# A sixth DMA addition in the mixers' sum: plane 5 onto plane 7, and two planes left for the matrix engine

## The chip, the core and the metric

One core of a Trainium2 chip. TensorE (PE) multiplies matrices; VectorE (DVE), ScalarE (ACT) and GpSimd (POOL) work on rows of 128 partitions; SyncE (SP) issues most DMAs, POOL the adding ones. The metric is the device time of one execution in microseconds (us). The kernel before took 647.63 us as the median of three runs, 646.95 to 648.19.

## What is computed

The input is x, 8 sequences (here called batches) of 1024 rows of 256 numbers. For every batch:

- `u = layernorm(x)`; four mixers each make `sigmoid(u Wg + bg) * tanh(u Wv + bv)` and a decay `0.001 + 0.998 sigmoid(u Wd + bd)`, and scan `h_t = a_t h_(t-1) + x_t` along the 1024 rows; a router picks the two best mixers of each row, and their h, weighted by a softmax of two, are summed
- `x = x + layernorm(sum)`
- then one of eight experts per batch, picked by the mean over the rows, computes a hidden layer of 64 with relu and goes back to 256; its result, gated, is added after a layernorm in the same manner.

## The kernel before

The rows of the state h lie transposed: four mixers times two halves of the 256 columns make eight planes of 128 partitions by 1024 elements, `hid[:, p]`. Plane p belongs to mixer p // 2 and half p % 2. PE makes each plane in 6 banks of 512 columns (gate, decay and value, two chunks each), 48 banks to a batch, six f16 matmuls of 512 columns to a bank, into three PSUM banks in rotation. ACT empties each bank (`evacuate`). DVE multiplies gate and value (`multiply`), scans (`scan`), and multiplies the scanned plane with the mixer's weights (`weigh`). The last batch is cut in two halves of rows and has 16 pieces of half the length.

**The sum over mixers.** The weighted planes of one half must be added up and turned back into rows. Five of the six additions are DMAs that add one plane onto the plane two above: `add_plane(bt, p)` adds plane p onto p + 2, for p from 0 to 4. Each needs plane p + 2 weighed and the addition onto plane p landed. What is then left, planes 5, 6 and 7 (`TURNED`), PE turns by matmuls with an identity, eight of 128x128 to a plane, into `ps_tok`, where they add up.

**Three batches at once.** `run(bt, nx, pv)` works on batch bt, finishes the batch before it (pv), and prepares the next one (nx). So the planes of pv are turned while PE makes the first planes of bt (before its bank 6). From `ps_tok` DVE takes moments (`a_moments`), POOL a power (`power("a")`, the reciprocal root), DVE the residual sum (`residual`) and its moments (`t_moments`); ACT normalises (`normalise_t`), PE turns the rows (`turn_u`) and the router and the expert follow (`route`, `down`, `up`, `y_moments`, `scale_normed_rows`, `finish`).

**What sets the order.** Nothing is planned at run time: each engine has a list written out by hand in its block's `run_first`, `run` and `last`, with positions as bank numbers (`if i == 24: turn_u(pv)`) or as a sequence of calls (DVE). Semaphores release across engines: `plane_added[p]`, `plane_turned`, `weighed`, `main_read` and others. A wait stops everything behind it on its engine. SP is one queue too: in `run` it loads x of nx, the expert, transposes x by DMA (`move_x`), loads the residual rows, writes and reloads the weights of nx (`save_comb`, `load_comb`: a write to DRAM, its landing awaited, then four broadcasts of 512 KB), stores the rows of pv, and waits for `plane_turned`.

Lines to follow in the profile: L1425 the bank matmuls, L1439 the turned planes, L1404 the turned weights, L1376 `turn_u`; L523 the adding DMAs; L871 to L879 moments, L996 `multiply`, L977 `scan`, L989 `weigh`, L886 the shift that waits for a power, L1009 `residual`, L1086 `finish`; L630 and L636 `evacuate`, L690 and L713 ACT's row scalings, L604 `shares`, L960 `weights_of`, L967 `copy_weights`; L312, L326 and L366 SP's loads of x and of the weights, and its store.

Of the kernel before, what the change touches and what calls it, by code (L numbers as in the profile page):

```python
# [51 lines left out]
def mixer_kernel(nc, x, Wg, bg, Wv, bv, Wd, bd, gate_W, ln_g, ln_b, bn_g, bn_b, bn_mean, bn_var,  # L52
# [9 lines left out]
    TURNED = (5, 6, 7)  # L62
# [21 lines left out]
    with ExitStack() as ctx:  # L84
# [114 lines left out]
        plane_added = [sem(f"plane_added{p}") for p in range(5)]  # L199
# [110 lines left out]
        def _(sp):  # L310
# [167 lines left out]
        def _(pool):  # L478
# [58 lines left out]
            def run_first(bt, nx):  # L537
# [6 lines left out]
                add_plane(bt, 4)  # L544

            def run(bt, nx, pv):
# [8 lines left out]
                add_plane(bt, 4)  # L555

            def last(bt, pv):
# [7 lines left out]
                power("y", y_root_in, y_root, pv)  # L565
                add_rows(pv, 0)
                power("a", a_root_in, a_root, bt, 0)
                add_plane(bt, 0, 1)
                power("t", t_root_in, t_root, bt, 0)
                add_rows(pv, 1)  # L570
                add_plane(bt, 1, 1)
                power("a", a_root_in, a_root, bt, 1)
# [8 lines left out]
        def _(act):  # L581
# [186 lines left out]
            def run(bt, nx, pv):  # L768
                for i, bank in enumerate(banks(bt)):
# [7 lines left out]
                    if i == 25:  # L777
                        normalise_x(nx, (0, 1))
                    if i == 27:
# [3 lines left out]
                        router_sigmoids(pv)  # L783
                    if i == 28:
                        high_rows_x(nx, 1)
                    if i == 29:
                        hidden_part(pv, 0)
                    if i == 31:
# [16 lines left out]
            def last(bt, pv):  # L805
                for i, bank in enumerate(banks(bt)):
                    if i == 15:
                        normalise_t(pv, tiles(0))
                        normalise_t(pv, tiles(1))
                    if i == 16:  # L810
                        high_u(pv, 0)
                        high_u(pv, 1)
                    if i == 18:
                        router_sigmoids(pv)
                    if i == 25:
                        hidden_part(pv, 0)
                        hidden_part(pv, 1)
                        copy_high_h(pv, 0)
                    if i == 27:
                        high_h(pv, 0)  # L820
                    if i == 28:
                        copy_high_h(pv, 1)
                        high_h(pv, 1)
# [842 lines left out]
```

## Time and profile before

| | |
|---|---|
| median of 3 runs | 647.63 us (646.95 to 648.19) |
| the profiled execution | 648.25 us, its span 646.5 us |
| PE busy | 616.0 us, 95% of the span |
| DVE busy | 570.3 us, 88% |
| ACT busy | 460.1 us, 71% |
| POOL busy | 110.4 us, 17% |
| mean granted clock of TensorE | 0.982 |
| the 42 adding DMAs of planes | 512 KB or 256 KB each, issued by POOL |

Busy times come from the first part of the profile's page. A timeline row gives the start, the length of the row and, in brackets, how long the engine had been idle before it and what ended that. A row of several instructions (x8) is merged, and its length is that of all of them.

### The profile page before, as it was taken

How to read it: one execution, taken by the hardware profiler on the slowest of the kernel's cores; microseconds unless marked ns; L12 is line 12 of the kernel's file. 1: busy time of each engine (PE TensorE's matmuls, PEld its weight loads, DVE VectorE, ACT ScalarE, POOL GpSimd, SP SyncE). 2: the span in 40 equal slices, each digit the busy share in tenths (PEclk: the TensorE clock that was granted, in tenths of full speed). 3: DMA queues.
4: the chain of work that ended last, by engine and by line, in shares of the span. 5: the costliest groups of instructions: out<-in, count | busy, mean ns of one | idle time of the engine just before them, and what ended most of it. 6: DMA issues, size and time to landing. Idle time of an engine off the chain costs nothing. (4 is left out here: it accounts for less than half of the span.)

```text
span 646.5 us, 9471 instructions
## 1 busy us (share of the span) xinstructions
PE 616.0 (95%) x3310; PEld 310.2 (48%) x3310; DVE 570.3 (88%) x1084; ACT 460.1 (71%) x793; POOL 110.4 (17%) x113
## 2 busy tenths in 40 slices
PE   8999999999999999999999999999999999899873
PEld 5444454544544554544544554444544554544531
DVE  6898969998889989998899988998899988889766
ACT  4758657978589576978589576886589676777414
POOL 2110103002120203102120212112120112113111
PEclk9999999999999999999999999999999999899787
DMA  8942862185704666094713666075632765332213
GB/s 224 234 132 40 182 169 102 27 182 100 251 10 82 152 135 200 13 195 84 235 42 77 145 129 218 13 163 99 193 102 48 161 132 163 78 81 51 49 41 102
DMA packets 76504, 78.15 MB, mean 121 GB/s; under 512 B 36724, under 2 KB 66728, under 8 KB 76456
## 3 DMA queue, kind: packets, MB, share of 16 engines
q1 hardware_dynamic: 70120, 56.31, 30.7%
q0 software_dynamic: 6336, 21.24, 18.0%
q8 instruction: 26, 0.43, 0.3%
q14 instruction: 22, 0.18, 0.1%
HBM read 38.85 MB, written 8.53 MB: 73 GB/s over the span
## 5 line engine op out<-in xcount | busy, mean ns | idle before, releaser
L1425 PE MATMUL ps_main<-xh,w_hi 128*128 128x512 f16 x768 | 291.5, 380 | 4.1 <-ACT decay_s L630 2.3
L1425 PE MATMUL ps_main<-xl,w_hi 128*128 128x512 f16 x768 | 291.0, 379 | 0.0
L1425 PE MATMUL ps_main<-xh,w_lo 128*128 128x512 f16 x768 | 291.0, 379 | 0.0
L977 DVE TENSOR_TENSOR_SCAN hid<-decay_s,hid 128x1024 f32<-128x1024 f32 (+1 forms) x64 | 137.9, 2155 | 3.2 <-DVE hid L996 0.5
L630 ACT ACTIVATE hid<-ps_main,vecs 128x512 f32<-128x512 f32 x128 | 88.9, 695 | 53.2 <-PE ps_main L1425 52.4
L1425 PEld LDWEIGHTS ps_main<-xh,w_hi 128*128 128x128 f16 x768 | 75.5, 98 | 106.4 <-ACT decay_s L630 11.6
L1425 PEld LDWEIGHTS ps_main<-xl,w_hi 128*128 128x128 f16 x768 | 75.1, 98 | 90.7
L630 ACT ACTIVATE decay_s<-ps_main,vecs 128x512 f32<-128x512 f32 x128 | 88.8, 694 | 39.3 <-PE ps_main L1425 39.0
L630 ACT ACTIVATE gate_s<-ps_main,vecs 128x512 f32<-128x512 f32 x128 | 88.3, 690 | 39.7 <-PE ps_main L1425 38.8
L1425 PEld LDWEIGHTS ps_main<-xh,w_lo 128*128 128x128 f16 x768 | 75.1, 98 | 78.1
L996 DVE TENSOR_TENSOR hid<-gate_s,hid 128x1024 f32<-128x1024 f32 (+1 forms) x72 | 78.9, 1099 | 6.4 <-ACT hid L630 5.9
L523 POOL DMA_DIRECT2D hid<-hid x42 | 37.4, 891 | 251.3 <-DVE hid L989 167.9
L989 DVE TENSOR_TENSOR hid<-hid,comb_all 128x1024 f32<-128x1024 f32 (+1 forms) x72 | 79.1, 1102 | 1.0
L636 ACT ACTIVATE decay_s<-decay_s 128x1024 f32<-128x1024 f32 (+1 forms) x72 | 69.4, 964 | 0.0
L871 DVE BATCH_NORM_STATS2 stats_a<-ps_aux 128x6 f32<-128x256 f32 x64 | 22.1, 418 | 15.6 <-PE ps_aux L1439 15.6
L499 POOL TENSOR_TENSOR root_a<-root_in_a,neg_half 128x8 f32<-128x8 f32 (+1 forms) x9 | 19.1, 2127 | 95.8 <-DVE root_in_a L879 95.8
L690 ACT ACTIVATE normed<-resid,shift_t,root_t 128x256 f32<-128x256 f32 x60 | 31.0, 590 | 3.8 <-DVE shift_t L886 3.8
L643 ACT ACTIVATE u_split<-ps_aux 128x512 f16<-128x512 f32 x32 | 18.6, 594 | 17.7 <-PE ps_aux L1465 16.7
L690 ACT ACTIVATE x_in<-x_in,shift_x,root_x 128x256 f32<-128x256 f32 x56 | 29.4, 621 | 0.0
L713 ACT ACTIVATE normed<-ps_aux,shift_y,root_y 128x256 f32<-128x256 f32 x48 | 25.0, 585 | 4.2 <-DVE shift_y L1079 4.2
L1439 PE MATMUL ps_aux<-ident,hid 128*128 128x128 f32 x204 | 26.6, 291 | 1.3 <-ACT x_in L713 1.1
L499 POOL TENSOR_TENSOR root_x<-root_in_x,neg_half 128x8 f32<-128x8 f32 (+1 forms) x9 | 20.1, 2234 | 42.3 <-DVE root_in_x L879 42.3
(156 smaller groups left out, 597.4 us busy)
## 6 DMA issues: line engine op xcount, KB each, us to landing
hid<-hid POOLq DMA_DIRECT2D x35, 512.0 KB, 5.2
comb_all<-comb_dram SPq DMA_DIRECT2D x32, 512.0 KB, 5.7
x_in<-in_L_attn_x SPq DMA_DIRECT2D x16, 512.0 KB, 10.3
resid<-in_L_attn_x SPq DMA_DIRECT2D x8, 1024.0 KB, 6.1
out<-resid SPq DMA_DIRECT2D x7, 1024.0 KB, 9.2
hid<-hid POOLq DMA_DIRECT2D x7, 256.0 KB, 3.3
expert<-experts SPq DMA_DIRECT2D x8, 192.5 KB, 2.2
w_stage<-in_L_attn_Wg SPq DMA_DIRECT2D x4, 256.0 KB, 4.0
```

The lines of the kernel that those rows point to most:

```text
L499: pool.tensor_tensor(root[key][:, span(c)], root_in[key][:, span(c)], neg_half[:, span(c)], ALU.pow).then_inc(rooted, units(c))
L523: pool.dma_start(hid[:, p + KT, tokens(c)], hid[:, p, tokens(c)], accum_op=ALU.add).then_inc(plane_added[p], 16)
L630: act.activation(dst, ps_main[:, i % BANKS], ACT.Tanh if kind == VALUE else ACT.Sigmoid, bias=vecs[:, col:col + 1], scale=Q_W).then_inc(ma ...
L636: act.activation(d, d, ACT.Copy, bias=0.001, scale=0.998).then_inc(decay_ready, 1)
L690: ins = act.activation(out[:, t], rows[:, t], ACT.Identity, bias=shift[key][:, t:t + 1], scale=root[key][:, t:t + 1])
L713: act.activation(rows[:, t], ps_tok[:, t], ACT.Identity, bias=shift["y"][:, t:t + 1], scale=root["y"][:, t:t + 1]).then_inc(y_normed, 1)
L871: ins = dve.bn_stats(out=stats[key][:, t], in_=rows(t))
L977: dve.tensor_tensor_scan(states(pc), staged(decay_s, pc, pc.c), states(pc), start, ALU.mult, ALU.add).then_inc(scanned, 1)
L989: dve.tensor_tensor(src, src, comb_all[:, m, tokens(pc.c)], ALU.mult).then_inc(weighed, 1)
L996: dve.tensor_tensor(v, staged(gate_s, pc, pc.c), v, ALU.mult).then_inc(input_ready, 1)
L1425: ins = pe.matmul(ps_main[:, i % BANKS], w[:, 3 * m + kind, k, half * P:(half + 1) * P], v[:, bt.par, span(c), k], start=(n == 0), stop=(n ...
L1439: ins = pe.matmul(ps_tok[:, t, k * P:(k + 1) * P], hid[:, p, tile(t)], ident[:], is_transpose=True, start=(p == (LATE_TURNED if c else TUR ...
```

## The change

A sixth addition: `add_plane(bt, 5)` adds plane 5 onto plane 7 after plane 7 is weighed. PE turns two planes (6 and 7) of a full batch instead of three; the last batch, cut in halves, keeps its three (`CUT_TURNED`) and six (`LATE_TURNED`). The turning moves from bank 6 to bank 8 in `run` and stays at bank 5 in `last`; plane 7 now waits for `plane_added[5]`. SP waits for `plane_turned` first, then stores pv, loads x for the batch after nx, and only then writes and reloads nx's weights, all four of them behind the wait. DVE begins `run` with `multiply` and `scan` of plane 0, and `a_moments` comes behind them, so that `residual` follows `a_moments` directly. Several positions in `run` and `last` of ACT, DVE and PE move.

```diff
-    TURNED = (5, 6, 7)
+    TURNED = (6, 7)
+    CUT_TURNED = (5, 6, 7)
...
 SP  def run(bt, nx, pv):
-                load_next_x(bt, nx)
                 load_expert(pv)
+                load_resid(bt)
                 move_x(nx)
-                load_resid(bt)
+                sp.wait_ge(plane_turned, len(TURNED) * (bt.n + 1))
+                store(pv)
+                if nx.n + 1 < B:
+                    load_next_x(nx, Batch(nx.n + 1, bt.par, False))
                 load_weights(bt, nx)
-                store(pv)
-                sp.wait_ge(plane_turned, len(TURNED) * (bt.n + 1))
...
 POOL  run_first, run
                 add_plane(bt, 4)
+                add_plane(bt, 5)
...
 ACT  run
                     if i == 44:
                         scale_normed_rows(pv, nx, (0, 1))
-                    if i == 45:
+                        scale_normed_rows(pv, nx, (2, 3))
+                        scale_normed_rows(pv, nx, (4, 5))
                         shares(nx)
-                        scale_normed_rows(pv, nx, (2, 3))
-                    if i == 46:
-                        scale_normed_rows(pv, nx, (4, 5))
...
 DVE  run
-                a_moments(pv)
                 multiply(bt, pcs[0])
                 scan(bt, pcs[0])
+                a_moments(pv)
                 residual(pv)
                 t_moments(pv)
                 x_moments(nx)
                 scale_t(pv)
                 multiply(bt, pcs[1])
+                multiply(bt, pcs[2])
                 weigh(bt, pcs[0])
-                scale_x(nx)
                 scan(bt, pcs[1])
                 weigh(bt, pcs[1])
-                multiply(bt, pcs[2])
                 scan(bt, pcs[2])
+                scale_x(nx)
+                route_logits(pv)
                 multiply(bt, pcs[3])
-                route_logits(pv)
...
-                weigh(bt, pcs[5])
                 scale_y(pv)
                 multiply(bt, pcs[6])
+                scan(bt, pcs[6])
                 weights_of(nx)
-                scan(bt, pcs[6])
+                copy_weights(nx, False)
+                weigh(bt, pcs[5])
                 weigh(bt, pcs[6])
-                copy_weights(nx, False)
                 multiply(bt, pcs[7])
                 scan(bt, pcs[7])
                 weigh(bt, pcs[7])
                 finish(pv)
...
 DVE  last
+                multiply(bt, pcs[4])
                 scan(bt, pcs[3])
                 weigh(bt, pcs[3])
+                multiply(bt, pcs[5])
                 route_logits(pv)
-                multiply(bt, pcs[4])
-                multiply(bt, pcs[5])
...
 PE  turn_plane
-                if p < (4 if c else 7):
+                if p < (4 if c else 7 if pv.cut else 8):
                     pe.wait_ge(plane_added[p - KT], 16 * (pv.n + (c or 0)) + 16)
...
 PE  run
-                    if i == 6:
-                        turn_planes(pv, (5, 6, 7))
+                    if i == 8:
+                        turn_planes(pv, TURNED)
                     if i == 24:
                         turn_u(pv)
-                    if i == 26:
+                    if i == 25:
                         route(pv)
                     if i == 30:
                         down(pv)
-                    if i == 38:
+                    if i == 39:
                         up(pv)
-                    if i == 39:
                         gates(nx)
 PE  last
                     if i == 5:
-                        turn_planes(pv, (5, 6, 7))
-                    if i == 17:
+                        turn_planes(pv, TURNED)
+                    if i == 18:
                         turn_u(pv)
```

Positions that move besides, each within its list: in `run` of ACT `normalise_x` (0, 1) from 25 to 24, `router_sigmoids` 27 to 29, the second `hidden_part` 31 to 33; in `last` of ACT the second half of `normalise_t` from 15 to 16, `router_sigmoids` 18 to 20, `hidden_part` 25 to 24, the previous batch's rows from 35, 38 and 40 to 36 and 37, `normalise_first_t` from 47 to 46; in `last` of PE `down` 24 to 25, `up` 31 to 30, the first turned planes of the last batch 39 to 38.

## Rows read from the trace of the kernel before

**Rows 1.** Stretches: length, busy PE, PEld, DVE, ACT, POOL; the sum is of six laps

```profile
458.06:530.90 72.84, 72.46 (x397) 36.37 (x396) 67.65 (x122) 56.88 (x98) 12.77 (x9) 1.00 0.49 126
sum 440.91, PE 436.64 PEld 216.46 DVE 405.06 ACT 339.10 POOL 76.63; mean PE 72.77 PEld 36.08 DVE 67.51 ACT 56.52 POOL 12.77
```

**Rows 2.** Timeline of PE: bank 6 of the first lap; a turning, bank 6 behind it

```profile
92.61 0.38 PE L1425 MATMUL ps_main<-xh,w_hi 128*128 128x512 f16 x1
...
162.94 2.78 PE L1439 MATMUL ps_aux<-ident,hid 128*128 128x128 f32 x24
165.56 0.38 PE L1425 MATMUL ps_main<-xh,w_hi 128*128 128x512 f16 x1
```

**Rows 3.** Timeline of DVE behind the turning, in run

```profile
165.76 2.75 DVE L871 BATCH_NORM_STATS2 stats_a<-ps_aux 128x6 f32<-128x256 f32 x8 [1.26 <-PE ps_aux L1439]
...
173.05 0.14 DVE L886 SCALAR_TENSOR_TENSOR shift_a<-moments_a,root_a 128x8 f32<-128x8 f32 x1
```

**Rows 4.** Timeline of POOL: the same power in run and in last

```profile
169.76 2.50 POOL L499 TENSOR_TENSOR root_a<-root_in_a,neg_half 128x8 f32<-128x8 f32 x1 [11.70 <-DVE root_in_a L879]
...
536.64 1.67 POOL L499 TENSOR_TENSOR root_a<-root_in_a,neg_half 128x8 f32<-128x8 f32 x1 [10.53 <-DVE root_in_a L879]
```

**Rows 5.** Timeline of DVE behind the turning, in last

```profile
532.82 2.75 DVE L871 BATCH_NORM_STATS2 stats_a<-ps_aux 128x6 f32<-128x256 f32 x8 [0.28 <-PE ps_aux L1439]
...
538.34 0.17 DVE L886 SCALAR_TENSOR_TENSOR shift_a<-moments_a,root_a 128x8 f32<-128x8 f32 x1 [1.85 <-POOL root_a L499]
...
545.24 0.69 DVE L996 TENSOR_TENSOR hid<-gate_s,hid 128x512 f32<-128x512 f32 x1
```

**Rows 6.** Timeline of DVE, second lap: x moments, then the shift that ACT awaits

```profile
180.73 2.71 DVE L871 BATCH_NORM_STATS2 stats_x<-x_in 128x6 f32<-128x256 f32 x8 [0.73 <-DMA x_in<-in_L_attn_x]
...
184.29 0.17 DVE L886 SCALAR_TENSOR_TENSOR shift_t<-moments_t,root_t 128x8 f32<-128x8 f32 x1
```

**Rows 7.** Timeline of PE: bank 22 of the first lap and of the second

```profile
113.33 0.38 PE L1425 MATMUL ps_main<-xh,w_hi 128*128 128x512 f16 x1
...
187.20 0.39 PE L1425 MATMUL ps_main<-xh,w_hi 128*128 128x512 f16 x1 [0.76 <-ACT decay_s L630]
```

**Rows 8.** Timeline of DVE at a batch's end

```profile
152.95 0.22 DVE L960 TENSOR_TENSOR comb<-share,chosen 128x32 f32<-128x32 f32 x1 [0.73 <-ACT share L604]
...
155.38 1.22 DVE L989 TENSOR_TENSOR hid<-hid,comb_all 128x1024 f32<-128x1024 f32 x1
...
157.42 1.23 DVE L996 TENSOR_TENSOR hid<-gate_s,hid 128x1024 f32<-128x1024 f32 x1 [0.63 <-ACT hid L630]
...
162.22 2.28 DVE L1086 TENSOR_TENSOR resid<-normed,resid 128x2048 f32<-128x2048 f32 x1
```

**Rows 9.** Timeline of ACT at a batch's end: one pair of scaled rows

```profile
151.20 1.02 ACT L713 ACTIVATE normed<-ps_aux,shift_y,root_y 128x256 f32<-128x256 f32 x2 [0.70 <-DVE shift_y L1079]
```

**Rows 10.** Timeline of PE: bank 0 of the second lap's batch

```profile
154.84 0.38 PE L1425 MATMUL ps_main<-xh,w_hi 128*128 128x512 f16 x1
```

**Rows 11.** An adding DMA's issue, and landings of three (issued 157.2, 83.4, 347.1)

```profile
157.21 0.86 POOL L523 DMA_DIRECT2D hid<-hid  x1 [4.93 <-DVE hid L989]
...
DMA to landing us min/median/max: 5.5/5.5/5.5
...
DMA to landing us min/median/max: 5.2/5.2/5.2
...
DMA to landing us min/median/max: 4.6/4.6/4.6
```

**Rows 12.** SP's loads of x behind the turning, and their landings

```profile
167.65 3.71 SPq L312 DMA_DIRECT2D x_in<-in_L_attn_x  x2
...
DMA to landing us min/median/max: 10.2/11.1/12.1
```

**Rows 13.** Timeline of the last batch: PE behind bank 16, DVE's route

```profile
551.82 3.48 PE L1376 MATMUL ps_aux<-ident,normed 128*128 128x128 f32 x16 [3.49 <-ACT normed L690]
...
558.71 0.17 DVE L1030 TENSOR_TENSOR r<-ps_misc,br_all 128x8 f32<-128x8 f32 x1 [2.23 <-PE ps_misc L1490]
```

More of the change, by code:

```diff
@@ L198, in mixer_kernel @@
         weighed = sem("weighed")
-        plane_added = [sem(f"plane_added{p}") for p in range(5)]
+        plane_added = [sem(f"plane_added{p}") for p in range(6)]
         add_go = sem("add_go")
@@ L555, in run @@
                 add_plane(bt, 4)
+                add_plane(bt, 5)
             def last(bt, pv):
@@ L565, in last @@
                 power("y", y_root_in, y_root, pv)
+                power("a", a_root_in, a_root, bt, 0)
                 add_rows(pv, 0)
-                power("a", a_root_in, a_root, bt, 0)
                 add_plane(bt, 0, 1)
-                power("t", t_root_in, t_root, bt, 0)
                 add_rows(pv, 1)
                 add_plane(bt, 1, 1)
+                power("t", t_root_in, t_root, bt, 0)
                 power("a", a_root_in, a_root, bt, 1)
@@ L776, in run @@
                         high_u(pv, 1)
-                    if i == 25:
+                    if i == 24:
                         normalise_x(nx, (0, 1))
@@ L786, in run @@
                     if i == 29:
+                        router_sigmoids(pv)
                         hidden_part(pv, 0)
-                    if i == 31:
+                    if i == 33:
                         hidden_part(pv, 1)
@@ L999, in a_moments @@
             def a_moments(pv, c=None):
-                dve.wait_ge(plane_turned, len(TURNED) * (pv.n + 1) + (len(LATE_TURNED) if c else 0))
+                if pv.cut:
+                    dve.wait_ge(plane_turned, len(TURNED) * pv.n + len(CUT_TURNED) + (len(LATE_TURNED) if c else 0))
+                else:
+                    dve.wait_ge(plane_turned, len(TURNED) * (pv.n + 1))
                 moments_of("a", lambda t: ps_tok[:, t], chunk_linker(a_link, STAT_LINKS, pv, c), a_root_in, pv, c)
@@ L1279, in last @@
             def last(bt, pv):
+                pcs = pieces(bt)
                 a_moments(pv)
                 residual(pv)
-                pcs = pieces(bt)
                 t_moments(pv)
@@ L1290, in last @@
                 multiply(bt, pcs[2])
+                weigh(bt, pcs[1])
                 multiply(bt, pcs[3])
-                weigh(bt, pcs[1])
                 scan(bt, pcs[2])
                 weigh(bt, pcs[2])
+                multiply(bt, pcs[4])
                 scan(bt, pcs[3])
                 weigh(bt, pcs[3])
+                multiply(bt, pcs[5])
                 route_logits(pv)
-                multiply(bt, pcs[4])
-                multiply(bt, pcs[5])
                 low_u(pv)
@@ L1309, in last @@
                 weigh(bt, pcs[6])
+                multiply(bt, pcs[7])
                 join_h(pv, 1)
-                multiply(bt, pcs[7])
                 low_h_late(pv, 0)
@@ L1317, in last @@
                 multiply(bt, pcs[8])
+                multiply(bt, pcs[9])
                 scan(bt, pcs[8])
-                multiply(bt, pcs[9])
-                multiply(bt, pcs[10])
                 scale_y(pv)
@@ L1323, in last @@
                 scan(bt, pcs[9])
+                multiply(bt, pcs[10])
                 weigh(bt, pcs[9])
@@ L1334, in last @@
                 scan(bt, pcs[12])
+                scale_t(bt, 0)
                 multiply(bt, pcs[13])
-                scale_t(bt, 0)
+                scan(bt, pcs[13])
+                multiply(bt, pcs[14])
                 weigh(bt, pcs[12])
-                multiply(bt, pcs[14])
-                scan(bt, pcs[13])
                 scan(bt, pcs[14])
@@ L1435, in turn_plane @@
                 pe.wait_ge(weighed, PLANES * pv.n + PLANES * (c or 0) + p + 1)
-                if p < (4 if c else 7):
+                if p < (4 if c else 7 if pv.cut else 8):
                     pe.wait_ge(plane_added[p - KT], 16 * (pv.n + (c or 0)) + 16)
+                turned_first = (LATE_TURNED if c else CUT_TURNED if pv.cut else TURNED)[0]
                 for t in tiles(c):
                     ins = pe.matmul(ps_tok[:, t, k * P:(k + 1) * P], hid[:, p, tile(t)], ident[:],
-                                    is_transpose=True, start=(p == (LATE_TURNED if c else TURNED)[0] and t % 2 == 0), stop=(m == M - 1),
+                                    is_transpose=True, start=(p == turned_first and t % 2 == 0), stop=(m == M - 1),
                                     skip_group_check=True)
@@ L1620, in last @@
                         route(pv)
-                    if i == 24:
+                    if i == 25:
                         down(pv)
-                    if i == 31:
+                    if i == 30:
                         up(pv)
-                    if i == 39:
+                    if i == 38:
                         turn_first_planes(bt)
```

28 lines of the change are left out of this document (14 added, 14 removed).

## The prediction

> **What bounds the kernel now.** I read the page's busy shares first (PE 95%, DVE 88%), then busy times per stretch, cut where PE turns the planes. A lap from turning to turning is one batch, and PE is busy in 436.6 of six laps' 440.9 us [rows 1]: a PE lap nearly without holes. The first five laps take 440.91 - 72.84 = 368.07, 73.61 each. The first alone, from the bank behind one turning to that behind the next, is 165.56 - 92.61 = 72.95 [rows 2]. So PE sets the pace, but DVE has 67.5 us of work in the same lap [rows 1], and the waits between them decide: PE's one large hole in the second lap comes behind ACT [rows 7], because x landed 0.73 late for DVE [rows 6]. The chain of waits shows only the cut batch's tail, so the laps are read from the timelines.
>
> I follow three points of a lap: R, where PE goes on behind the turned planes; bank 22, the first bank that needs ACT to be through the first half of `normalise_t`; and bank 0 of the next batch. Before, in the first lap: R 92.61, bank 22 at 113.33, bank 0 at 154.84, R 165.56 [rows 2, 7, 10]. R to bank 22 is 16 banks in 20.72, 1.295 a bank.
>
> **Removed: eight turned matmuls a batch.** 24 take 165.56 - 162.94 = 2.62, so 0.109 each and 0.87 for a plane [rows 2]. Seven batches make 6.1 us, if PE alone set the pace.
>
> **Moved: a_moments behind multiply and scan of plane 0.** Before, both fill the time in which POOL makes root_a: `stats_a` to `shift_a` is 173.05 - 165.76 = 7.29 [rows 3]. In `last`, where nothing stands between, it is 5.52, with 1.85 of waiting for POOL [rows 5]. After, the wait is in every lap: DVE idles 1.85 there, while the two moved pieces fill the idle time in front of `stats_a` instead (1.26 before) [rows 3]. The bound below is no wait; above, POOL's 2.50 of `run` instead of 1.67 [rows 4], a wait of 2.7. I take 1.85, since DVE idles beside POOL in the new order as in `last`. The Trainium skill ("SBUF — State Buffer", section "Who interferes with whom") says that a DVE instruction with two inputs in SBUF and a GpSimd instruction that reads SBUF hold each other up; by it the 2.50 would be the price of the multiply beside it, the new place would have the short one, and the sum would stay at the lap below rather than 0.85 above.
>
> **R to bank 22.** `stats_a` starts R + 0.20 (165.76 against 165.56) [rows 2, 3]. To `shift_a` 5.52, on to the end of `t_moments` 545.24 - 538.34 = 6.90 [rows 5], x moments 184.29 - 180.73 = 3.56 [rows 6]: `scale_t` at R + 16.18. From there to bank 22 it is 187.20 - 184.29 = 2.91 where PE waits for it [rows 6, 7]. So bank 22 starts no earlier than R + 19.09. PE needs only 14 banks now, since R lies behind bank 7 instead of bank 5: 14 x 1.295 = 18.13. A new hole of 0.96 a lap, larger than the 0.87 that is saved.
>
> **Moved: SP's loads.** Before, x went behind three weight broadcasts and a store and landed 10.2 and 12.1 after issue [rows 12]. Then 3.5 MB were through some 15 us behind R; after, only the 1 MB store is ahead of 1 MB of x. I estimate x, by that pace and with a start-up, at about R + 10 and need it at R + 12.6, so its waits go (0.73 in the second lap [rows 6]). Plane 0's weights come behind x, written and reloaded; by the same pace at about R + 16, needed by `weigh` at about R + 18.6. Hidden, with 2 us of cover; each us beyond that costs DVE one. `load_resid` ahead of `move_x` lies in an empty stretch of SP's queue: nothing.
>
> **Bank 22 to bank 0.** Before 154.84 - 113.33 = 41.51 [rows 7, 10]. In the new list ACT scales three pairs of rows before it empties bank 44 (1.02 a pair [rows 9]) and `shares` stands behind them. PE has three PSUM banks, so bank 47 waits for bank 44 emptied: about 0.6 of hole (between nothing and 1.0, one pair). `route` one bank sooner meets its sums some 0.15 early; the spread of ACT's work at banks 29 to 33 may give 0.3 back. 41.96.
>
> **Bank 0 to R.** ACT has but one pair left behind bank 46, so it empties bank 47 at about 1.4 behind bank 0's start, and `multiply` of plane 7 starts at 1.45 (2.58 before, with a wait of 0.63 [rows 8, 10]). Multiply, scan and weigh of plane 7: 162.22 - 157.42 = 4.80 [rows 8]. Then the new DMA: POOL issues 157.21 - 156.60 = 0.61 behind the `weigh` that ended at 155.38 + 1.22 [rows 8, 11]. Landings of such adds are 4.6 alone, 5.2 behind a neighbour still in flight, 5.5 beside a weight broadcast [rows 11]; the broadcasts now wait, the addition before it may still run: 4.9. Plane 7's eight matmuls 0.87. Sum 1.45 + 4.80 + 0.61 + 4.9 + 0.87 = 12.63 (12.3 to 12.95). PE alone needs 8 x 1.295 + 1.75 = 12.1: so PE waits half a us for the addition. Behind the waiting matmul stand all of PE's banks; DVE, with `finish`, multiply and scan, waits for the same. The Trainium skill ("DMA: Bandwidth & Descriptors", section "Queues, rings and completion order") has each DMA engine take turns between queue rows, packet by packet. The trace's 5.5 beside a broadcast against 4.6 alone agrees [rows 11]; by it alone, without the addition before it in flight, 4.6 would stand and a lap be 0.3 shorter.
>
> **The lap, and the sum.** 19.09 + 41.96 + 12.63 = 73.68 against 73.61. What the plane saves goes into the three holes. For the whole run: the first R comes at 92.61 + 2.59 - 0.87 = 94.33, its next bank 0 at 155.38 against 154.84: +0.54. Five laps +0.07 each: +0.35. In `last` the turning stays at bank 5, so PE stands until the addition lands: `stats_a` comes 12.83 behind bank 0, before 532.82 - (154.84 + 368.07) = 9.91: +2.92. PE idles about 3 us there; where it idled 3.49, the 16 matmuls behind it took 3.48 in place of 1.75 [rows 13], so up to 0.87 more on the eight of plane 7; half: +0.45. Then `last`'s new lists: two multiplies fill DVE's wait of 2.23 for the route [rows 13], `route` is one bank sooner behind `turn_u`, `normalise_first_t` comes one bank sooner, and PE reaches the end of its banks about 1.0 sooner from `stats_a`, the turned rows of the last half 2.6 sooner: -2.6 (-1 to -3.5). Sum +1.66. The profiled execution's 648.25 (span 646.5 and 1.75 around it) becomes 649.9; it is 0.62 above the median, so 649.3 in the measure of the runs.
>
> **Rivals.**
> (A) PE keeps its plane: `scale_t` and the addition are in time, because POOL's power or the landing is shorter in the new place. For it: DVE is busy for 67.5 of a lap's 73.5 [rows 1], and x no longer comes late. Against: the sums above, which leave 0.96 and 0.5 short. It decides at bank 22: with `scale_t` at R + 15.2 or earlier the hole is gone. The lap is then about 72.1, five laps -7.5; with the first lap without its hole (-0.45), `last` at +0.3 and the rest: about 640. With only one hole gone, about 644. This is the other side.
> (B) The additions' chain sets the lap: plane 7's addition lands late (a us later, beside plane 4's addition, or the weights for plane 0 held up behind x), a lap of 74.7, five laps +5.5: about 655. For it: POOL issues planes 3, 4 and 5 within 6 us. Against: 5.2 for the third of such a row before [rows 11].
> (C) No effect: everything is given back exactly, within 0.2%: 647.6. That PE does not turn fewer matmuls is excluded by the list.
>
> **How the numbers follow.** Forecast 0.45, its own range 646.5 to 652.5 (laps 73.4 to 74.1, `last` -1 to -3.5); A 0.30; B 0.15; C 0.10. From no change a measurement can tell about 0.2%, 1.3 us. Faster: A's 0.30 and 0.05 of the forecast, 0.35; same: C's 0.10 and 0.13 of the forecast, 0.23; slower: 0.42. The range takes in the half of A where one hole is left and most of B: 641.5 to 654.
>
> **What would show it.** Right: 148 turned matmuls at L1439, 56 fewer than before; `shift_a` idle 1.8 behind POOL in every lap; a hole of about 1 at bank 22 behind ACT; L1439 waiting for the DMA about 0.5 in `run` and 3 in `last`; no wait for x. Wrong: laps of 72 without holes, or a wait of `weigh` for the weights' broadcast.

## The result, and the profile after

The changed kernel takes **649.53 us** (median of 20 runs, 647.11 to 652.27), the kernel before on the same chip 646.46 (20 runs, 644.12 to 648.19): a ratio of **1.0045, 95% interval 1.0033 to 1.0057**. It is slower by 3.1 us. Run again, the same kernel gave 1.0061 (1.0042 to 1.0081). (The ratios here and below are not the quotients of two medians, and differ a little from them.)

The two profiled executions don't show this sum (their spans are 645.8 after and 646.5 before), and one has to know why before reading them: that of after has a span of 645.8 and took 647.59, near its fastest run, at a mean granted clock of 0.987 (the second one of the same kernel: span 648.5, clock 0.982); that of before took 648.25, above its own median, with long waits for x in its laps. So the laps are compared stage by stage, and the totals by the medians.

From the page of after, busy shares (its first part) and two lines of the DMA issues (count, size, median us from issue to landing):

```profile
PE 608.7 (94%) x3254; PEld 301.9 (47%) x3254; DVE 570.1 (88%) x1084; ACT 460.2 (71%) x793; POOL 111.0 (17%) x120
...
hid<-hid POOLq DMA_DIRECT2D x42, 512.0 KB, 4.6
...
x_in<-in_L_attn_x SPq DMA_DIRECT2D x16, 512.0 KB, 6.6
```

From the costliest groups of PE, the turned planes (busy us, mean ns of one | idle before, and for what):

```profile
L1446 PE MATMUL ps_aux<-ident,hid 128*128 128x128 f32 x148 | 20.0, 283 | 5.1 <-DMA hid<-hid 4.1 <-ACT x_in L718 0.5
```

The change did what it says: 148 turned tiles instead of 204, 7 us less of PE, seven more adding DMAs. Their median landing is 4.6 (4.6 to 5.5 in [rows 11]), that of x 6.6 (10.2 to 12.1 in [rows 12]). PE has less work and the kernel is slower, so PE now stands where it didn't before. The waits (us in total, times, longest) say at what:

```profile
DVE shift_a L889 <- POOL root_a L502: 15.0, 9, 1.9
...
DVE stats_a L874 <- PE ps_aux L1446: 8.2, 8, 5.1
...
PE ps_main L1431 <- ACT decay_s L635: 4.8, 6, 0.8
...
PEld ps_misc L1410 <- DVE comb L963: 4.5, 6, 0.9
...
PE ps_aux L1446 <- DMA hid<-hid: 4.1, 3, 2.3
```

`shift_a` waits for its power in all nine places (15.0 us); PE waits for ACT once a lap, six times 0.8 (bank 22), and at the turning of the weights (L1410) six times. The wait of the turned planes for the addition is one of 0.35 in the first lap and two in `last`. PE's timeline of the second lap, from its bank 0 on:

```profile
156.49 0.38 PE L1431 MATMUL ps_main<-xh,w_hi 128*128 128x512 f16 x1
...
166.85 2.14 PE L1446 MATMUL ps_aux<-ident,hid 128*128 128x128 f32 x16
...
168.82 0.38 PE L1431 MATMUL ps_main<-xh,w_hi 128*128 128x512 f16 x1
...
187.93 0.39 PE L1431 MATMUL ps_main<-xh,w_hi 128*128 128x512 f16 x1 [0.81 <-ACT decay_s L635]
...
194.00 1.03 PE L1497 MATMUL ps_misc<-wr_mul,u_sums 128*128 128x8 f32 x8 [0.27 <-ACT u_split L648]
...
228.64 0.29 PE L1410 MATMUL ps_misc<-ident,comb 128*32 128x128 f32 x1 [0.18 <-DVE comb L963]
...
242.53 0.38 PE L1431 MATMUL ps_main<-xh,w_hi 128*128 128x512 f16 x1
```

R (PE going on behind the turned planes) is at 168.82 and 242.53: a lap of 73.71. The bank of 187.93 starts 0.96 later than its place in PE's row of banks would have it (the bracket counts 0.81 from the end of the matmul before); this is the hole of [rows 7], now in every lap. DVE and POOL behind R show its cause:

```profile
169.03 2.75 DVE L874 BATCH_NORM_STATS2 stats_a<-ps_aux 128x6 f32<-128x256 f32 x8 [0.23 <-PE ps_aux L1446]
...
172.85 1.67 POOL L502 TENSOR_TENSOR root_a<-root_in_a,neg_half 128x8 f32<-128x8 f32 x1 [8.69 <-DVE root_in_a L882]
...
174.54 0.17 DVE L889 SCALAR_TENSOR_TENSOR shift_a<-moments_a,root_a 128x8 f32<-128x8 f32 x1 [1.85 <-POOL root_a L502]
...
185.02 0.17 DVE L889 SCALAR_TENSOR_TENSOR shift_t<-moments_t,root_t 128x8 f32<-128x8 f32 x1
```

DVE waits only 0.23 for the turned planes (1.26 in [rows 3]) but 1.85 for the power, and `scale_t` stands at 185.02, R + 16.20. POOL's power is the short one of [rows 4], 1.67. In `last` the turning is at bank 5, and both planes wait for their additions:

```profile
533.59 1.06 PE L1446 MATMUL ps_aux<-ident,hid 128*128 128x128 f32 x8 [1.51 <-DMA hid<-hid]
536.93 1.94 PE L1446 MATMUL ps_aux<-ident,hid 128*128 128x128 f32 x8 [2.28 <-DMA hid<-hid]
538.66 0.63 PE L1431 MATMUL ps_main<-xh,w_hi 128*128 128x512 f16 x1
```

Behind the idle 2.28 eight tiles take 1.94 instead of 1.06 and a bank matmul 0.63 instead of 0.38: PE is at the lower of its two clocks, 1.2 instead of 2.4 GHz (the granted clock is 0.52 from 537 to 540, and 1.00 in the 3 us behind that).

### The profile page after: what moved, and what is told of

The parts are those of the page before. It is cut to its first block, busy times and chain, and to the rows that moved or that the text cites. A ratio compares the mean times of both kernels' runs of the same rounds, so it can differ in the third digit from the quotient of the medians.

```text
span 645.8 us, 9374 instructions
## 1 busy us (share of the span) xinstructions
PE 608.7 (94%) x3254; PEld 301.9 (47%) x3254; DVE 570.1 (88%) x1084; ACT 460.2 (71%) x793; POOL 111.0 (17%) x120
## 4 chain that ended last, share of the span: by engine, by line
PE 35%; DVE 32%; ACT 20%; issue 8%; POOL 2%; DMA 2%; DVEq 0%; ACTq 0%; POOLq 0%; SPq 0%
PE ps_main L1431 28%; DVE hid L980 5%; ACT normed L695 4%; DVE resid L1015 4%; DVE stats_a L874 3%; DVE stats_t L874 3%; DVE stats_x L874 3%; ACT x_in L695 3%; PE ps_aux L1446 3%; ACT hid L635 3%; DVE stats_y L874 2%; ACT u_split L648 2%; DVE hid L999 2%; POOL root_a L502 2%; ACT gate_s L635 2%
## 5 line engine op out<-in xcount | busy, mean ns | idle before, releaser
L526 POOL DMA_DIRECT2D hid<-hid x49 | 44.4, 908 | 276.1 <-DVE hid L992 186.8
L502 POOL TENSOR_TENSOR root_a<-root_in_a,neg_half 128x8 f32<-128x8 f32 (+1 forms) x9 | 14.0, 1561 | 83.9 <-DVE root_in_a L882 83.9
L1015 DVE SCALAR_TENSOR_TENSOR resid<-ps_aux,root_a,resid 128x256 f32<-128x256 f32 x64 | 25.9, 477 | 0.0
L502 POOL TENSOR_TENSOR root_y<-root_in_y,neg_half 128x8 f32<-128x8 f32 (+1 forms) x9 | 14.0, 1552 | 67.6 <-DVE root_in_y L882 67.6
```

The source lines that it names most:

```text
L502: pool.tensor_tensor(root[key][:, span(c)], root_in[key][:, span(c)], neg_half[:, span(c)], ALU.pow).then_inc(rooted, units(c))
L526: pool.dma_start(hid[:, p + KT, tokens(c)], hid[:, p, tokens(c)], accum_op=ALU.add).then_inc(plane_added[p], 16)
L1015: ins = dve.scalar_tensor_tensor(t_rows(pv)[:, t], ps_tok[:, t], root["a"][:, t:t + 1], t_rows(pv)[:, t], ALU.mult, ALU.add)
```

## The experiments

Times are medians; each ratio is against the kernel before on the same chip. A lap is measured from `stats_a` to `stats_a`. In five laps it is, in us: before 72.95, 73.92, 73.21, 73.23, 74.76; after 73.67, 73.71, 73.90, 73.73, 73.94.

**1. The same kernel once more** (no edit).

> The changed kernel unedited, for a second trace and the spread of its clock. Theory (the saved plane is given back in holes of every lap, and the last batch's wait for the addition costs 3 to 4 us): ratio 1.003 to 1.006 to the kernel before, laps of 73.7 to 73.9 again, and a half-clock stretch behind the last batch's wait in nearly every run. Rival (the loss is the last batches' granted clock alone, chance from run to run): the laps differ between this trace and the first one, and the ratio follows the mean clock, 1.000 at 0.987.

650.33 us, ratio 1.0061 (1.0042 to 1.0081). Its laps are those of after within 0.08, its last stretch too (`stats_a` 74.54 behind the one before); all of the 2.7 us between the two spans lie behind 538.9, in the cut batch's tail, where the granted clock differs: 0.97 from 537 to 590 in the one, 0.91 in the other. So the laps repeat, and the loss in them is not chance: the rival is out, and the theory held as far as two traces tell. In both traces the clock falls behind the last batch's wait (0.52 and 0.50 from 537 to 540). The start of the run scatters too: the first R, 95.16 and 95.45 here, reaches from 94.42 to 96.49 in the runs below whose lists are the same up to it.

**2. SP's new order alone**, in the kernel before: x behind the turned planes and ahead of the weights, nothing else. (`run_first`, too, now loads x, behind `move_x`.)

```diff
 SP  run, in the kernel before
-                load_next_x(bt, nx)
                 load_expert(pv)
+                load_resid(bt)
                 move_x(nx)
-                load_resid(bt)
-                load_weights(bt, nx)
-                store(pv)
                 sp.wait_ge(plane_turned, ...)
+                store(pv)
+                load_next_x(nx, ...)
+                load_weights(bt, nx)
```

> The kernel before with SP's new order alone: wait for the turned planes, store, load x, then write and reload the weights. Theory: the waits for x (4.5 us in four laps of the trace before) go, and with them PE's holes of 0.9 and 1.7 at bank 22; 2 to 3 us faster than before, ratio 0.995 to 0.998. Rival (the weights for plane 0, now behind x, come too late for weigh of plane 0): DVE waits there in every lap, 0.5 to 2 us each, ratio 1.002 to 1.015.

644.49, ratio 0.9971 (0.9955 to 0.9986): 1.8 us faster than before, a little less than the theory's 2 to 3. Its laps are 72.91, 73.10, 73.21, 72.93 and 72.95, without a wait for x in any. So the kernel before lost some 1.8 us to SP's order in the median run, by the traces to late x; the five laps of its profiled execution lost 3.0 (368.07 against 365.10).

**3. The change without the sixth addition**: five additions and three turned planes on the new lists.

```diff
-    TURNED = (6, 7)
+    TURNED = (5, 6, 7)
 POOL  run_first, run
-                add_plane(bt, 5)
```

> The changed kernel with five additions as before: PE turns planes 5, 6 and 7, at bank 8, everything else in the changed order. It tells the addition from the reordering. Theory: PE turns 0.87 more a lap and waits for no addition; bank 0 to R becomes 8 x 1.295 + 2.62 = 12.98 where the changed kernel has some 12.9, so a lap of 73.7 to 74.0 as with six; in the last batch stats_a comes about 3 us sooner, so 2 to 4 us faster than the changed kernel in total: ratio 0.998 to 1.001. Rival (the addition itself is worth its 0.87 a lap): 5 us slower than the changed kernel, ratio 1.010 to 1.014.

648.73, ratio 1.0034 (1.0020 to 1.0048), laps 74.28 to 74.57. Theory and rival both missed: without the addition a lap is longer than the theory's 73.7 to 74.0, and in total the kernel is neither 2 to 4 us faster than the changed one nor 5 slower, but 0.8 faster, since the last `stats_a` comes 71.24 behind the one before instead of 74.59. DVE's `stats_a` of experiment 2, two laps apart by 73.10, and of this one, apart by 74.28:

```profile
165.72 2.75 DVE L873 BATCH_NORM_STATS2 stats_a<-ps_aux 128x6 f32<-128x256 f32 x8 [1.26 <-PE ps_aux L1441]
...
238.82 1.42 DVE L873 BATCH_NORM_STATS2 stats_a<-ps_aux 128x6 f32<-128x256 f32 x4 [1.25 <-PE ps_aux L1441]
```

```profile
169.60 2.75 DVE L872 BATCH_NORM_STATS2 stats_a<-ps_aux 128x6 f32<-128x256 f32 x8 [0.87 <-PE ps_aux L1444]
...
243.88 2.75 DVE L872 BATCH_NORM_STATS2 stats_a<-ps_aux 128x6 f32<-128x256 f32 x8 [0.87 <-PE ps_aux L1444]
```

The new lists, which make room for the sixth addition, cost 1.3 us a lap (6.8 in five laps, 371.9 against 365.1); the addition gives back 0.55 to 0.63 of that (74.28 to 73.71 in the second lap).

**4. The old order on DVE under the sixth addition.**

```diff
 DVE  run
+                a_moments(pv)
                 multiply(bt, pcs[0])
                 scan(bt, pcs[0])
-                a_moments(pv)
                 residual(pv)
```

> The changed kernel with the statistics of the mixers' sum put back at the head of VectorE's list in the laps, ahead of plane 0's product and scan, so that these two lie in root_a's wait as they did before. Theory (the sixth addition and the turning behind it come 3.5 us too late for that place): root_a's wait gone, but stats_a waits 3.5 to 4 us in each lap, residual and scale_t 1.6 us later, laps 75 to 75.5, time 656 to 659. Rival (TensorE sets the lap and VectorE has the slack): laps 73.7, time 649 to 651.

659.93, ratio 1.0221 (1.0198 to 1.0243), laps 75.22 to 75.48. The theory held, but for a time 0.9 us above its range. So with the turning at this late place `a_moments` had to move. DVE and POOL in its second lap:

```profile
171.16 2.75 DVE L874 BATCH_NORM_STATS2 stats_a<-ps_aux 128x6 f32<-128x256 f32 x8 [4.15 <-PE ps_aux L1446]
...
178.45 0.14 DVE L889 SCALAR_TENSOR_TENSOR shift_a<-moments_a,root_a 128x8 f32<-128x8 f32 x1
```

```profile
175.16 2.50 POOL L502 TENSOR_TENSOR root_a<-root_in_a,neg_half 128x8 f32<-128x8 f32 x1 [8.89 <-DVE root_in_a L882]
```

`shift_a` no longer waits, but DVE idles 4.15 for the turned planes. The power beside a multiply is 2.50 again, the value of [rows 4] in `run`, against 1.67 in the new place.

**5. `scale_t` earlier**: the hole at bank 22 by itself.

```diff
 DVE  run
                 t_moments(pv)
-                x_moments(nx)
-                scale_t(pv)
                 multiply(bt, pcs[1])
                 multiply(bt, pcs[2])
+                scale_t(pv)
+                x_moments(nx)
                 weigh(bt, pcs[0])
```

> The changed kernel with scale_t two products earlier, ahead of the mean and variance of x instead of behind them. Theory (the hole of 0.96 us at bank 22 in every lap is the price of scale_t's place in the new list, and TensorE sets the lap): scale_t about 0.9 us earlier, the hole at bank 22 gone or under 0.2, laps near 73.0, time 645 to 646.5. Rival (VectorE's list has no slack from R on, so that the time comes back in a later hole, at the turning of the weights): hole gone, laps still 73.6 to 73.8, time 649 to 650.

644.58, ratio 0.9989 (0.9974 to 1.0004), laps 73.00 to 73.30. The theory held: by medians 5 us less than the changed kernel for a swap of two calls, by the two profiled spans 3.8 (642.0 against 645.8), of which 3.3 lie in the five laps (365.6 against 368.95).

```profile
168.22 2.08 DVE L874 BATCH_NORM_STATS2 stats_a<-ps_aux 128x6 f32<-128x256 f32 x6 [0.27 <-PE ps_aux L1446]
...
183.42 0.17 DVE L889 SCALAR_TENSOR_TENSOR shift_t<-moments_t,root_t 128x8 f32<-128x8 f32 x1 [0.31 <-POOL root_t L502]
```

`shift_t` now comes 15.20 behind `stats_a`, not 15.99 as in after, and DVE waits 0.31 for POOL's power there, so it is as early as the power allows; PE no longer waits for ACT at bank 22.

**6. The same swap without the sixth addition** (the edits of 3 and 5 together).

> The changed kernel with scale_t's move and without the sixth addition anywhere: five additions and three turned planes, on the change's other lists. Theory (with the hole at bank 22 gone TensorE sets the lap, so that the eight more turned tiles cost their full 0.87 us): laps 73.8 to 74.0, time 646 to 647. Rival (VectorE's chain from R to R sets the lap and TensorE's 0.87 lie in its slack): laps 73.0 to 73.3, time 642 to 643.5, and then the sixth addition is worth nothing.

645.84, ratio 0.9996 (0.9983 to 1.0010), laps 73.63 to 73.91. Laps and time come out just below the theory's ranges, far from the rival's: with the hole gone the sixth addition is worth 0.6 a lap (0.56 to 0.66), not the whole 0.87 of a plane. That is what it is worth with the hole, too (3). PE's rows show where 0.2 to 0.3 stay. From the first turned tile to the next bank, 24 tiles take 2.62 here, as in [rows 2]; 16 take 1.97 in after (166.85 to 168.82), where two thirds of 2.62 would be 1.75.

**7. The turning of `last` at bank 8** instead of 5, as in `run`.

```diff
 PE  last
-                    if i == 5:
+                    if i == 8:
                         turn_planes(pv, TURNED)
```

> The changed kernel with one edit: in the last batch PE turns the planes of the batch before at bank 8 instead of bank 5. Theory: the addition's landing sets stats_a there, so stats_a starts at the same time within 0.3 us, but PE makes three banks (3.9 us) in what was a wait of 3.8 us, no half-clock stretch follows, and PE is no longer what the last batch waits for behind it; 2 to 4 us faster than the changed kernel, ratio to the kernel before 0.998 to 1.001. Rival (the last batch is bound by DVE from stats_a on, and PE's wait there is idle time without a price): within 1 us of the changed kernel, ratio 1.003 to 1.006.

650.04, ratio 1.0060 (1.0039 to 1.0081): nothing gained, as the rival had it. The waits for the additions go and `stats_a` comes 73.71 behind the one before instead of 74.59. But then PE, whose banks are used up earlier in its list, stands longer for the normalised rows, and works at the lower clock behind that wait:

```profile
534.97 2.20 PE L1446 MATMUL ps_aux<-ident,hid 128*128 128x128 f32 x16
...
556.76 3.37 PE L1382 MATMUL ps_aux<-ident,normed 128*128 128x128 f32 x16 [6.64 <-ACT normed L695]
```

In after this wait is 2.21. Three banks moved ahead of the turning are three banks missing behind it.

**8. No sixth addition where `last` would wait for it.**

```diff
 POOL  run
+                if bt.n < B - 2:
                     add_plane(bt, 5)
 PE  last
-                        turn_planes(pv, TURNED)
+                        turn_planes(pv, CUT_TURNED)
```

(and the counts that ACT, DVE and SP wait for)

> The changed kernel with the sixth addition left out once, for the batch whose planes are turned in the last stretch: three planes are turned there. Theory (the sixth addition's landing costs the last stretch its 3.3 us): stats_a of the last stretch 71 to 71.5 us behind the one before instead of 74.5, the laps unchanged at 73.7, time 646.5 to 647.5. Rival (the last stretch is paced by VectorE's list to its end, and the earlier start is lost again in waits for banks): stats_a as early, the time within 1 us of the changed kernel's, 649 to 650.

645.29, ratio 1.0006 (0.9987 to 1.0026): by medians 4 us less than the changed kernel, by the ratios 0.4%, 2.5 us. `stats_a` of the last stretch comes 71.23 behind the one before, the laps are as they were:

```profile
465.51 2.75 DVE L877 BATCH_NORM_STATS2 stats_a<-ps_aux 128x6 f32<-128x256 f32 x8 [0.23 <-PE ps_aux L1449]
...
536.74 2.75 DVE L877 BATCH_NORM_STATS2 stats_a<-ps_aux 128x6 f32<-128x256 f32 x8 [1.73 <-PE ps_aux L1449]
```

Its runs fall into two groups, 643.67 to 645.47 and 648.09 to 649.19, so its median is a rough measure. The profiled run is at 648.09; beside the repeat of the changed kernel (1) its first R comes 1.0 later (96.49 against 95.45), its last `stats_a` 2.2 sooner, and from there to the end both take 109.6. So the 3.3 us gained ahead of the last `stats_a` are not lost again behind it, and the rival is out.

**9. SP's order and the new lists of `last` alone**, five additions, the old lists in the laps. (The lists of `last` are those of DVE, ACT, PE and also POOL.)

> The kernel before with two of the change's parts: SP's new order and the new lists of the last stretch, with five additions, three turned planes and the old lists of the laps. Theory (the two parts are worth what they showed beside the sixth addition, 1.8 us for SP's order and about 3 us for the last lists): laps near 72.95, x never waited for, the way from the last stretch's stats_a to the end about 3 us shorter than with SP's order alone, time 641 to 642.5. Rival (the last lists only pay where that stretch begins late, as it does behind the sixth addition, and have nothing to gain in a stretch that starts on time): 644 to 645.

642.14, ratio 0.9926 (0.9900 to 0.9951): the theory held, and this is faster than before by 4 to 5 us without a sixth addition. Laps 72.89 to 73.17; from the last stretch's `stats_a` (529.32) to the end of the span it is 111.1, with SP's order alone 113.6.

**10. Both repairs together** (5 and 8): `scale_t` earlier, no sixth addition ahead of `last`.

> The changed kernel with both of the edits that helped it: scale_t ahead of the statistics of x in the laps, and the sixth addition left out for the batch that is turned in the last stretch. Theory (the two losses are separate, one in the laps and one in the last stretch, and add up): laps 73.05, stats_a of the last stretch 71 to 71.5 us behind the one before, time 639.5 to 641.5, some 5 us under the kernel before. Rival (both edits only bring TensorE's work to the same late end, which then is the limit): 643 to 644.5, as with scale_t's move alone.

642.78, ratio 0.9946 (0.9925 to 0.9967), laps 73.05 to 73.32, the last `stats_a` 71.07 behind. The theory's stages came, its total by 1.3 us not; the rival's total is the nearer one, by 0.2. It ends where experiment 9 does, a gain over 5 of 1.8.

**11. Filling `root_a`'s wait** with the weighing of plane 0, for which the weights are written back and their first quarter loaded ahead of SP's wait for the turned planes (on top of 10).

```diff
 SP  run
                 move_x(nx)
+                save_comb(nx)
+                load_comb(nx, 0)
                 sp.wait_ge(plane_turned, ...)
 DVE  run
                 a_moments(pv)
+                weigh(bt, pcs[0])
                 residual(pv)
```

(and these calls go from their old places further down)

> As the run with both edits, and the weighing of plane 0 put into root_a's wait of 1.85 us on VectorE; for it the mixers' weights are saved and the first quarter of them loaded ahead of SP's wait for the turned planes. Theory (VectorE's 3 idle us a lap, most of them root_a's wait, still hold the lap back): root_a's wait down to 1.2 to 1.6 (the power slower beside the product, as the 2.50 of rows 4 against 1.67), laps 72.5 to 72.8, 1.5 to 2.5 us less than with both edits alone. Rival (TensorE, idle for 0.6 us a lap, sets it): laps 73.05 as without, the same time.

653.77, ratio 1.0136 (1.0116 to 1.0157), laps 74.71 to 76.10: both theory and rival missed. The wait of `shift_a` did fall, to 1.56, behind a power of 2.54. But the broadcast, issued at 156.71, runs among the additions. POOL's issue of plane 5's addition and PE's matmuls of plane 7 wait in turn; then the landing of plane 4's addition, here and in experiment 10:

```profile
164.54 0.86 POOL L530 DMA_DIRECT2D hid<-hid  x1 [5.57 <-DMA hid<-hid]
```

```profile
169.63 0.63 PE L1453 MATMUL ps_aux<-ident,hid 128*128 128x128 f32 x4 [1.96 <-DMA hid<-hid]
```

```profile
DMA to landing us min/median/max: 8.4/8.4/8.4
```

```profile
DMA to landing us min/median/max: 6.1/6.1/6.1
```

Plane 3's lands after 7.0 instead of 4.6, and the new addition must wait for that landing, since it reads plane 5, onto which plane 3 is added: POOL issues it 2.2 behind the weighing of plane 7 (which ends at 162.35) instead of 0.6, and PE stands 1.96. So the change's SP order is not only good for x: with only the first of the four broadcasts ahead of the turning, the sixth addition is no longer in time.

**12. The two longest remaining holes of PE's lap filled** (on top of 10): the weights turned one bank later, the route one bank later.

```diff
 PE  run
-                    if i == 25:
+                    if i == 26:
                         route(pv)
-                    if i == 47:
-                        turn_weights(nx)
                     product(bt, i, bank, False)
+                turn_weights(nx)
 DVE  run
                 weights_of(nx)
-                copy_weights(nx, False)
                 weigh(bt, pcs[5])
                 weigh(bt, pcs[6])
+                copy_weights(nx, False)
```

(and `route_logits` behind `multiply` of plane 3)

> As the run with both edits, and TensorE's two remaining long holes of a lap are given work: the turning of the weights one bank later (0.48 us of hole behind the comb at bank 47), with VectorE's copy of them behind the weighing of planes 5 and 6, and the route one bank later (0.42 behind the sums of the turned rows), with VectorE's route behind one more product. Theory (with six additions in time, TensorE alone sets the lap, so that each hole removed is lap won): both holes gone, laps 72.2 to 72.5, time 3 to 4.5 us under both edits' alone, 638.5 to 640. Rival (VectorE, idle for 1.85 us in root_a's wait that nothing can fill, sets the lap, and the holes are only its shadow): the holes move to the turned planes or to the banks behind them, laps 72.9 to 73.1, time within 1 us of both edits'.

640.36, ratio 0.9924 (0.9893 to 0.9954), laps 72.95 to 73.20. For the laps the rival was right. The total, 2.4 less than 10 by medians, lies between the two, and the intervals of 10 and 12 overlap. PE's two holes are gone from their places, but PE now waits for ACT,

```profile
195.16 0.39 PE L1434 MATMUL ps_main<-xh,w_hi 128*128 128x512 f16 x1 [0.27 <-ACT gate_s L638]
...
226.66 0.39 PE L1434 MATMUL ps_main<-xh,w_hi 128*128 128x512 f16 x1 [0.38 <-ACT hid L638]
```

0.43 and 0.54 behind the banks' own pace. That VectorE sets the lap, the rival's reason, is not shown by this: what ends the waits is ACT. Of the 3.2 us between the two profiled spans 1.6 lie ahead of the first R (94.42 against 96.03), where the lists are the same, so they are scatter; 0.5 lie in the five laps and 0.7 in the last stretch (its `stats_a` 70.35 behind). With six additions a lap stays at 73.0, what it is with five on the old lists.

## Why the prediction came out as it did

Median 649.3 was forecast, 649.53 measured. The change was to be +1.66; by the medians it is +3.1, and between the two profiled executions -0.7. So the total agrees better than the steps do, and a part of that is luck (below). Step by step, all in us:

| step | forecast | after |
|---|---|---|
| wait of `shift_a`, each lap | 1.85 | 1.85 |
| `scale_t` behind R | 16.18 | 16.20 |
| bank 22 behind R | 19.09 | 19.11 |
| hole at bank 22 | 0.96 | 0.96 |
| bank 22 to bank 0 | 41.96 | 42.23 |
| of it, the hole at bank 47 | 0.6 | 0.55 |
| bank 0 to R | 12.63 | 12.33 |
| lap | 73.68 | 73.66 to 73.94 |
| bank 0 of the second lap's batch, against before | +0.54 | +1.65 |
| `stats_a` behind bank 0 in `last`, clock included | 13.28 | 13.47 |
| from that `stats_a` to the end, against before | -2.6 | -6.8, repeated -4.1 |

**The plane that PE doesn't turn is given back at bank 22.** Removing eight tiles saves PE 0.87 a lap; the order that the sixth addition asks for on DVE uncovers POOL's power and delays `scale_t`, and the hole is 0.96. It belongs to that order and not to the missing tiles: in experiment 3, with three planes turned, it is 0.96 as well. Experiment 5 is the proof: with `scale_t` moved the hole goes and the lap falls to 73.05. It is also rival A with half of its condition met (`scale_t` 15.4 behind R): A's 644 for one hole gone fits the 644.58, but the lap is 73.05, and the 72.1 that A reckoned without holes came in no run, since the other holes stay and, by 12, move. Rival B did not come (bank 0 to R is 12.33, shorter than forecast); experiment 11, with laps of 74.7 to 76.1 and 653.77, shows what it would have looked like. Rival C lies outside the interval.

**The wait for the new addition, 0.5 forecast, was 0.2.** The landing was the mis-sized term: 4.9 taken, 4.5 measured (this line is of the addition issued at 163.29):

```profile
DMA to landing us min/median/max: 4.5/4.5/4.5
```

It lands at 167.79, and the next bank starts 1.03 later, plane 7's eight tiles (0.87) between them. The trace brackets no wait there, but the 16 tiles take 1.97 instead of 1.75. That it is this wait is worked out from these times: plane 7's first tile would stand 0.16 behind the landing, as it does where the trace brackets the wait (0.16 in the first lap of experiment 8). Where the weights no longer run beside an addition the landing is the short one also with five additions: in experiment 2 the addition issued at 157.17 lands after 4.6, before it was 5.5 [rows 11]. By the Trainium skill ("DMA: Bandwidth & Descriptors", section "Queues, rings and completion order") the engines alternate between queue rows packet by packet, so that an addition alone should have the short landing; 4.5 here, and 8.4 against 6.1 with a broadcast in flight in experiment 11, agree.

**Bank 22 to bank 0: the hole came, two other terms missed.** The hole behind ACT's three pairs of rows came. The trace of after hides it, because the turned weights lie inside it and take the bracket (0.18 for DVE's `comb`). But bank 47 starts 0.55 behind its pace (0.10 before, for the turned weights), and 0.06 behind the end of the row in which ACT empties bank 44:

```profile
228.07 0.72 ACT L635 ACTIVATE hid<-ps_main,vecs 128x512 f32<-128x512 f32 x1
```

```profile
228.85 0.39 PE L1431 MATMUL ps_main<-xh,w_hi 128*128 128x512 f16 x1
```

Experiment 12 moves the turned weights away from there, and bank 47 (226.66 above) still waits, 0.54 and for ACT. So the wait for `comb`, 0.34 by the banks' pace, lies inside the forecast hole and is not added to it. What missed: the gain of 0.3 at banks 29 to 33 did not come (their holes sum to 0.60, before 0.64), and `route` waits 0.42 (0.15 forecast). The hole itself adds 0.45 instead of 0.6, and the expert's matmuls (L1509) stand between the banks for 1.72 instead of 1.91, so that the stretch is only 0.27 longer than forecast.

**The power.** The forecast's upper bound, a wait of 2.7, is excluded: 1.67 beside an idle DVE in the new place, 2.50 beside a multiply (4), 2.54 beside the weighing (11). The rule of the Trainium skill ("SBUF — State Buffer", section "Who interferes with whom"), that DVE operations with two inputs in SBUF and GpSimd's reads hold each other up, agrees with these three.

**The first lap** was under-priced by 1.1 at its bank 0: the turning takes 2.29 there instead of 1.75, it begins 0.29 later than forecast, and 0.27 lie between bank 22 and bank 0. The forecast gave the first lap no wait of its own for the addition. But in `run_first` the first broadcast of the weights does not wait for the turned planes, and the sooner it follows the new addition, the later that lands: issued 0.53 behind it, the addition lands after 7.0 (experiment 8); 0.85 behind, after 5.9 (10); 1.31, after 5.3 (after); 1.81, after 4.9 (7). The lists up to there are the same in these four. It fits the collision of 11, and it makes the start of the run scatter.

**`last`.** The wait for the additions was right in size (13.28 and 13.47), the half clock behind it included. The new lists gave more than their bounds (-1 to -3.5). Alone (9 against 2) they bring 2.4 by medians, what was forecast. Where the rest comes from stays open: from the last `stats_a` to the end the runs with the new lists take 106.9 to 111.1, and two runs of one kernel (after and its repeat) differ by 2.7 there, with the granted clock. Experiment 7 shows only that three banks made ahead of the turning are missing in PE's next wait.

**x, and the luck in the total.** The waits for x went, as forecast. But the base of the forecast still held them: it took the profiled execution of before to be 0.62 over the median, and it was 1.8 over the one of 20 runs. The forecast's own points put the last `stats_a` at 537.06 (155.38 + 5 x 73.68 + 13.28) and the rest of the span at 111.1 (113.7 before, less 2.6). In after and its repeat the last `stats_a` comes at 538.9, 1.8 later, and the rest takes 106.9 and 109.6, 4.2 and 1.5 less than that. The first lap and the laps cost more than forecast, the tail less, and that the median then lies within 0.3 of the forecast is in part luck.

Taken in one order, each run against the one named with it, the medians part the change into: SP's order -1.8 (2), the lists of `last` -2.4 (9 against 2), the lists of `run` +6.6 (3 against 9), the sixth addition -3.4 in the laps (8 against 3) and +4 to +5 in `last` (the result and 1 against 8). Such steps add up to the whole by construction, so their sum is no check. The traces give one for the large terms: the lists of `run` cost 7.0 in five laps (371.9 against 364.9), the addition gives back 2.9 there (368.95), and in the last stretch it costs 3.4 (74.59 against 71.23).

## What to carry to other kernels

A shorter job on the engine that sets the pace pays only if what it waits for next is no later: write down the next point at which it needs another engine, and what the order that makes the saving possible does to that point. Time a multi-part change part by part, since here two side edits were worth 4 us, and the headline edit with the order it asked for cost 7 to 8. When a DMA joins a chain that a tuned kernel waits for, keep bulk transfers off the queues until it has landed, and leave it out of the one stretch where there is no work to cover it.

## What the runs showed of the hardware

An accumulating DMA of 512 KB from SBUF to SBUF took 4.5 to 4.6 us from issue to landing for all six new additions in the laps of after. It took 6.1 when issued 1.1 behind another, in each of these laps, and 7.0 and 8.4 for such a pair beside one 512 KB broadcast from DRAM (11). Where no other addition was issued just before it, it could still take more, up to 5.3 in these laps.

PE's clock fell behind waits of some 2 us in the middle of dense work: behind the 1.96 shown in experiment 11 (granted 0.69 from 169.6 to 172), and behind 1.51 and 2.28 with eight tiles between them in after (0.52 from 537 to 540). The bank matmuls take 0.63 instead of 0.38 behind both, so that such a wait is paid twice. Not each time, though: behind 2.10 of idle in the first lap of experiment 8 the bank matmuls took 0.38, and behind 2.21 in `last` of after 16 tiles of the normalised rows took 1.97, against 1.91 in the laps, both at a granted clock of 1.00.
